# Copies of spill tiles by SP's DMAs or by ScalarE and VectorE, in a two-layer graph network on one core

## The chip, the core and the metric
The kernel runs on one core of a Trainium2 chip. The metric is the device time of one execution in microseconds, lower is better. The engines are TensorE (PE: matrix products), VectorE (DVE), ScalarE (ACT), GpSimd (POOL) and SyncE (SP), which here only issues DMAs. Each runs its own list of instructions in order; semaphores order the engines among each other. A DMA adds 16 to its semaphore when all of it has landed. SBUF is the on-chip memory with 128 partitions, PSUM holds what TensorE writes, and DRAM is the device memory outside of the core.

## The reference
There are 6,250 nodes with 128 features and 106,250 edges, sorted by destination: 50,000 random pairs both ways, and a loop at each node. Node features pass through a layer norm and a ReLU and then through three rounds over the edges:

```
h = relu(layernorm(x))
h = relu(segment_mean((h @ W1.T + b1)[src], dst))          # first round
x = x + segment_mean((h @ W2.T + b2)[src], dst)            # second round
h = relu(layernorm(x))
m = relu([h[src], emb[type]] @ msg_W.T + msg_b)            # third round
x = x + layernorm(h + segment_mean(m, dst) @ upd_W.T + upd_b) * g + b
```

## The kernel before
**Layout.** Nodes are cut into 49 tiles of 128. Edges are cut into 104 groups of 1,024; four groups make a block. The first 18 blocks (15 in the third pass) are summed with sorted edges, the remaining groups by gathering rows with GpSimd's indirect DMAs. Within a block the 4,096 edges are sorted by the tile of their source: a bucket for each of the 49 source tiles, with at most 128 edges each, and 3 more buckets for what spills over. The 52 buckets are cut into 8 units (`UNITS`: four of 7 buckets, four of 6). The destinations of a block lie in a window of 256 nodes.

**First pass (layer 0), for each block b and unit u.** VectorE writes two one-hot matrices of the unit (`make_hots`, line 2025 and following): `from_hot`, edges by source node in the tile, and `dst_hot`, edges by destination in the window. Both have three slots, used in turn by the running unit number n = 8b + u; in the trace the slots of `dst_hot` are named dst_hot, dst_hot and src_in_all, those of `from_hot` src_hot, src_hot and from_hot_end. TensorE multiplies the two into counts, the near matrix (`near_build`). ScalarE takes the counts out of PSUM in two halves (`near`, line 1296) and once more as bytes (`near_bytes`, line 1301). TensorE multiplies near with the table `htab2` of node features, which is held as a top and a rest part (`near_add`). SP stores near_bytes to `near_tab` in DRAM (`store_near`, line 806), for the second pass, and for odd u below block 15 also the `dst_hot` of that unit to `dst_tab` (`store_dst`, line 813), for the third. Before VectorE may write a slot of `dst_hot` again, three units later, it waits until that store has landed (`dst_stored`, line 2038). The same engines sort the next block's edges between the units, and GpSimd gathers rows for the groups that have no block.

**Spill tiles.** The three spill buckets of a block belong to source tiles of the block's own neighbourhood: three tiles of `htab2` from `first_tile[4b]` on. TensorE's program has fixed addresses, so these three tiles, 128 x 768 numbers of 4 bytes, are copied to a fixed place first, from an address in a register that is loaded from `first_tile`. In the first pass the place is `spilled_first`. ScalarE copies it in `near_of` at unit 5 of each block (lines 1287 to 1292), and TensorE waits for it at bucket 49, in unit 7 (line 1481).

**Second pass (layer 1).** Two blocks are done as a pair in 16 units of 4 or 3 buckets. SP loads near_tab back, five units ahead, into a ring of six slots (`load_near`, line 834). ScalarE widens the bytes in two halves a unit (`widen`, line 1329), and TensorE multiplies them with `htab2` (`loaded_unit`). Unit 15 of each pair uses the spill tiles of both blocks: `spilled0` for the first, `spilled1` and `spilled2` (2 tiles and 1) for the second. VectorE copies them at unit 11 of the pair (`copy_spills`, line 2546, called at line 2602). GpSimd gathers rows at the same time, 8 DMAs for each group, and adds of finished windows, layer norms and stores of finished nodes run in between. At the end of unit 7 of the first pair SP also stores `group_types` and loads all of x into `xres` again (lines 855 to 857).

**Order.** Each engine's program is unrolled, so the order of the code is the order of issue. On SP the first pass runs for each unit: dst_tab store (odd u), near_tab store, code stores (u = 2). The second runs: early stores, one near load, at one place the load of x. A wait of SP holds everything behind it in SP's list.

Of the kernel before, what the change touches and what calls it, by code (L numbers as in the profile page):

```python
# [28 lines left out]
GROUPS_STEP = 4  # L29
# [6 lines left out]
def gnn_program(nc, N, x, src, dst, first_dst, etype_cols, etype, W1T, b1, W2T, b2, embT, msgWT, msg_b,  # L36
                updWT, upd_b, ln_g, ln_b, out):
    fp32 = mybir.dt.float32
# [11 lines left out]
    SPILL = 3  # L50
# [51 lines left out]
    with ctx:  # L102
# [598 lines left out]
        def _(sp):  # L701
# [100 lines left out]
            def store_near(b, u):  # L802
# [3 lines left out]
                sp.dma_start(near_tab[b, :, UNITS[u][0]:UNITS[u][-1] + 1, :].rearrange("p j f -> p (j f)"),  # L806
                             near_bytes[n % 2][:, 0:len(UNITS[u]) * WIN_B]).then_inc(near_stored[n % 2], 16)

            def store_dst(b, u):

                n = b * U + u
                sp.wait_ge(hots_ready, n + 1)
                sp.dma_start(dst_tab[b, :, UNITS[u][0]:UNITS[u][-1] + 1, :], dst_hot[n % 3][:, 0:len(UNITS[u]), :])\
                    .then_inc(dst_stored[n % 3], 16)
# [24 lines left out]
            for layer in range(LAYERS):  # L839
                def step(b, first):  # L840
                    c = Count(sp, layer, b, first)
                    for u in range(U):
                        if layer == 0:
                            if b < STORED and u % 2:
                                store_dst(b, u)
                            store_near(b, u)
                            if u == 2 and b < STORED:
                                store_codes(b, b + 1)
                            continue
                        if layer == 1:  # L850
                            early_stores(b * U + u)
                            if b * U + u > 0:
                                load_near(b * U + u + RING - 1)
                            if first and u == U - 1:
                                sp.wait_ge(rows_laid, 2)
                                sp.dma_start(group_types, types_row[:, :]).then_inc(edges_in, 16)
                                sp.dma_start(xres, x_v).then_inc(rows_in, 16)
                            continue
                        early_out(b * U + u)
                        if u >= 2 or not first:  # L860
                            sp.wait_ge(src_hot_ready, c.unit(u - 2, since=2))
                            load_unit(b, u)
                        if b * U + u >= 3 and u % 2 == 0:
                            load_dst(b * U + u - 1)
                        k = group_at(2, b * U + u + 1)
                        if k is not None:
                            if k >= 2:
                                sp.wait_ge(types_hot_ready[(k - 2) % 4], (k - 2) // 4 + 1)
                            load_types(types_in[k % 2], FIRST[2] + k, types_loaded[k % 4])
# [206 lines left out]
        def _(act):  # L1076
# [200 lines left out]
            def near_of(n):  # L1277

                slot, m = n % NEAR_SLOTS, len(UNITS[n % U])
                if n == 0:  # L1280
                    for h in range(2):
                        act.wait_ge(rest_h[h], STEPS)
                    for k in range(ROW_SLOTS):
                        act.wait_ge(rows_stored[k], 32 * len(range(k, STEPS, ROW_SLOTS)))
                if n >= NEAR_SLOTS:
                    act.wait_ge(unit_summed, n - NEAR_SLOTS + 1)
                if n % U == 5:
                    act.wait_ge(digits_ready, 1)
                    act.wait_ge(unit_summed, n // U * U)
                    first = act.value_load(first_tile[0:1, bass.ds(n // U * GROUPS_STEP, 1)], min_val=0, max_val=TILES - SPILL)  # L1290
                    nc.scalar.activation(spilled_first[:, :, :, :], htab2[:, bass.ds(first, SPILL), :, :], ACT.Copy)\
                        .then_inc(spill_copied, 1)
                for h, (at, most) in enumerate(NEAR_HALVES):
                    own = min(most, m - at)
                    act.wait_ge(near_built, 2 * n + h + 1)
                    nc.scalar.activation(near[slot][:, at:at + own, :], near_ps[h][:, 0:own, :], ACT.Copy)\  # L1296
                        .then_inc(near_made, 1)
                act.wait_ge(near_made, 2 * n + 2)
                if n >= 2:
                    act.wait_ge(near_stored[n % 2], 16 * (n // 2))  # L1300
                nc.scalar.activation(near_bytes[n % 2][:, 0:m * WIN_B], near[slot][:, 0:m, :].bitcast(fp32).rearrange("p j f -> p (j f)"), ACT.Copy)\  # L1301
                    .then_inc(bytes_made, 1)
# [92 lines left out]
        def _(pe):  # L1395
# [75 lines left out]
            def near_add(n, h):  # L1471
# [6 lines left out]
                for j in range(at, min(at + most, len(UNITS[u]))):  # L1478
                    t = UNITS[u][j]
                    if t == TILES:  # L1480
                        pe.wait_ge(spill_copied, b + 1)
                    last = wide_sum(bsum_ps[0][b % 2], htab2[:, t, :, :] if t < TILES else spilled_first[:, t - TILES, :, :],
                                    near[n % NEAR_SLOTS][:, j, :], t == 0, t == BUCKETS - 1)
                if h == 1:
# [61 lines left out]
            for layer in range(LAYERS):  # L1546
# [36 lines left out]
                def loaded_unit(n):  # L1583
# [5 lines left out]
                    if pair == 0 and s < PAIR - 1:  # L1589
                        pe.wait_ge(rest_made, [v for v in range(NV) if PAIR_UNITS[s][-1] in tiles_of(v)][0] + 1)  # L1590
                    if PAIR_UNITS[s][-1] >= TILES if n < PAIRED else s == U - 1:
                        pe.wait_ge(spills_copied, pair + 1)
                    if n < PAIRED and s == PAIR - 1:
                        pe.wait_ge(near_widened, 2 * n + 2)
                        for b in range(2):
# [171 lines left out]
        def _(dve):  # L1767
# [626 lines left out]
            for layer in range(LAYERS):  # L2394
# [59 lines left out]
                def main(b, first):  # L2454
# [88 lines left out]
                        if b == NB[0] - 1 and u >= 3:  # L2543
                            far_edges(u - 3)

                    def copy_spills(pair):

                        if pair == 0:
                            dve.wait_ge(edges_in, EDGE_LOADS + 32)
                        else:  # L2550
                            dve.wait_ge(unit_summed, OFF[1] * U + pair * PAIR)
                        for k in range(2 if 2 * pair + 1 < NB[1] else 1):
                            own = dve.value_load(first_tile[0:1, bass.ds((2 * pair + k) * GROUPS_STEP, 1)], min_val=0,
                                                 max_val=TILES - SPILL)
                            if k == 0:
                                last = V.tensor_copy(spilled[0][:, :, :, :], htab2[:, bass.ds(own, SPILL), :, :])
                            else:
                                V.tensor_copy(spilled[1][:, :, :, :], htab2[:, bass.ds(own, SPILL - 1), :, :])
                                last = V.tensor_copy(spilled[2][:, :, :, :], htab2[:, bass.ds(own + (SPILL - 1), 1), :, :])
                        last.then_inc(spills_copied, 1)  # L2560

                    for u in range(U):
                        at = b * U + u
                        hot_next, done = group_at(layer, at + 1), group_at(layer, at - behind)
# [33 lines left out]
                        if layer == 0:  # L2598
                            sort_step(u)
                        if layer == 1:  # L2600
                            if at % PAIR == min(11, (LAST[1] - 1 - at // PAIR * PAIR) // 2):
                                copy_spills(at // PAIR)
                            if at in (16, 17):
                                types_of_rows(at - 16)
                            early_rows(at)
# [175 lines left out]
```

## Time and profile before

| | us |
|---|---|
| median of 3 runs | 1538.27 (1536.66 to 1545.77) |
| profiled execution | 1539.62, its span 1537.3 |
| busy PE / PE weight load / DVE / ACT / POOL | 1311.4 / 1205.0 / 1149.7 / 1198.5 / 1079.7 |
| first pass | from about 40 to 600 |
| second pass | from about 620 to 975 |
| third pass | from about 1005 to 1537 |

The profile is one execution. In its views an engine's name with q (SPq, ACTq, DVEq) stands for that engine's sequencer, which loads registers and issues DMAs; such instructions count as no busy time. A square bracket behind an instruction in the timeline is the idle time of its engine just before it, with what ended it. A view of waits adds these up by the line that waited and the line that ended the wait.

### The profile page before, as it was taken

Reading aid. Unit: us, or ns where it says so; the run is one execution under the profiler, and the core shown is the slowest. Engines: PE = TensorE matmul, PEld = TensorE weight load, DVE = VectorE, ACT = ScalarE, POOL = GpSimd, SP = SyncE. Lnnn points to the kernel's source line nnn. Section 1 sums busy time; section 2 is a strip of 40 time slices with the busy share of each in tenths; the row PEclk is TensorE's granted clock in tenths of the full one; section 3 lists DMA queues with packets and bytes.
Section 4 is the critical chain, followed back from the end, with each engine's and each line's share of the span. In section 5 each row is a group of like instructions: output and inputs, shape, how many; then the busy total and the mean of one; then the engine's idle time right before and its main releaser. Section 6 shows DMA issues by size and latency. Waiting matters only on the chain.

```text
span 1537.3 us, 35034 instructions
## 1 busy us (share of the span) xinstructions
PE 1311.4 (85%) x13033; PEld 1205.0 (78%) x13033; DVE 1149.7 (75%) x2404; ACT 1198.5 (78%) x1397; POOL 1079.7 (70%) x1015
## 2 busy tenths in 40 slices
PE   0489889888988988789899899689999999999992
PEld 0388878787887888577777777589999999999992
DVE  7899989898999987524344434577788888877875
ACT  6589988888898997768688788567777877877773
POOL 4767767788777772677777777277777777777771
PEclk9999999999999999899999999899999999999997
DMA  7244444444444334675556556688878887877771
GB/s 181 86 144 141 163 147 135 137 157 146 141 153 151 123 103 130 179 201 142 170 144 184 167 173 172 203 219 236 231 228 230 248 243 220 240 231 217 239 211 56
DMA packets 191400, 269.87 MB, mean 176 GB/s; under 512 B 29416, under 2 KB 149896, under 8 KB 191224
## 3 DMA queue, kind: packets, MB, share of 16 engines
q1 hardware_dynamic: 163576, 210.86, 44.0%
q0 software_dynamic: 27648, 56.68, 14.3%
q8 instruction: 108, 1.77, 0.5%
q14 instruction: 68, 0.56, 0.1%
HBM read 190.99 MB, written 76.44 MB: 174 GB/s over the span
## 4 chain that ended last, share of the span: by engine, by line
PE 26%; DVE 21%; POOL 19%; issue 16%; ACT 8%; DMA 6%; DVEq 3%; SPq 0%; ACTq 0%; POOLq 0%
PE banks L1397 26%; POOL rows_all L1011 18%; DVE region_b L1876 3%; DMA rows_all<-table,src_all 3%; DVE dst_hot L1876 3%; ACT near L1296 2%; ACT near_wide L1329 2%; DMA dst_slots<-dst_tab 2%; DVE src_hot L1876 2%; DVE hot L1876 1%; DVE region_b L1910 1%; DVEq L2398 1%; DVE src_in_all L1876 1%; ACT region_b L1107 1%; DVEq L1955 1%
## 5 line engine op out<-in xcount | busy, mean ns | idle before, releaser
L1011 POOL DMA_INDIRECT rows_all<-table,src_all x864 | 1026.5, 1188 | 354.0 <-issue 271.5
L1329 ACT ACTIVATE near_wide<-near_in 128x1024 fp32r<-128x1024 uint8 (+1 forms) x288 | 238.1, 886 | 69.9 <-PE banks L1397 61.9
L1296 ACT ACTIVATE near<-banks 128x1024 fp32r<-128x1024 f32 (+2 forms) x288 | 235.6, 854 | 69.8 <-PE banks L1397 67.6
L1397 PE MATMUL banks<-near,htab 128*128 128x256 f32 x1764 | 278.4, 297 | 0.0
L1397 PE MATMUL banks<-near_wide,htab 128*128 128x512 f32 x882 | 230.7, 411 | 14.5 <-ACT near_wide L1329 14.5
L1361 ACT ACTIVATE dst_wide<-dst_slots 128x1792 fp32r<-128x1792 bf16 (+1 forms) x120 | 190.4, 1586 | 65.8 <-DMA dst_slots<-dst_tab 45.8
L1397 PEld LDWEIGHTS banks<-near,htab 128*128 128x128 f32 x1764 | 230.4, 193 | 3.4
L1301 ACT ACTIVATE near_bytes<-near 128x1792 uint8<-128x1792 f32 (+1 forms) x144 | 229.2, 1591 | 4.6
L1397 PE MATMUL banks<-hot,rows_all 128*128 128x128 f32 x1728 | 215.4, 279 | 14.8 <-DMA rows_all<-table,src_all 14.8
L1397 PEld LDWEIGHTS banks<-hot,rows_all 128*128 128x128 f32 x1728 | 207.4, 195 | 19.2 <-issue 17.6
L1397 PEld LDWEIGHTS banks<-near_wide,htab 128*128 128x128 f32 x882 | 162.8, 194 | 60.7 <-ACT near_wide L1329 25.1
L1397 PE MATMUL banks<-type_rows,region_b 128*128 128x128 bf16 x1132 | 198.9, 220 | 2.8 <-DVE region_b L2322 2.6
L1397 PE MATMUL banks<-htab,src_hot 128*128 128x128 bf16 (+1 forms) x2340 | 188.7, 220 | 2.3 <-DVE src_hot L2443 2.1
L2406 DVE TENSOR_TENSOR agg<-agg,banks 128x128 f32 (+1 forms) x159 | 51.8, 326 | 182.2 <-PE banks L1397 156.1
L1397 PEld LDWEIGHTS banks<-htab,src_hot 128*128 128x128 bf16 x2340 | 163.8, 98 | 5.1 <-DVE src_hot L2443 2.4
L2460 DVE SCALAR_TENSOR_TENSOR message_rest<-banks,message_top 128x896 fp32r<-128x896 f32 (+1 forms) x120 | 122.1, 1018 | 56.1 <-ACT message_top L1364 56.0
L1397 PE MATMUL banks<-dst_hot,src_hot 128*128 128x256 bf16 x624 | 102.2, 278 | 40.7 <-ACT near L1296 22.4
L1397 PE MATMUL banks<-dst_wide,message_top 128*128 128x256 f32 x780 | 122.7, 295 | 14.1 <-DVE agg L2406 9.4
L1364 ACT ACTIVATE message_top<-banks 128x896 fp32r<-128x896 f32 (+1 forms) x120 | 102.6, 855 | 39.1 <-PE banks L1397 37.6
L1397 PE MATMUL banks<-dst_wide,message_rest 128*128 128x256 f32 x780 | 117.1, 289 | 4.9 <-DVE message_rest L2460 4.8
L1397 PEld LDWEIGHTS banks<-dst_wide,message_top 128*128 128x128 f32 x780 | 100.9, 191 | 16.2 <-issue 13.1
L1397 PEld LDWEIGHTS banks<-dst_wide,message_rest 128*128 128x128 f32 x780 | 102.7, 193 | 8.8 <-DVE message_rest L2460 8.1
(236 smaller groups left out, 1957.5 us busy)
## 6 DMA issues: line engine op xcount, KB each, us to landing
near_in<-near_tab SPq DMA_DIRECT2D x108, 192.0 KB, 2.6
near_tab<-near_bytes SPq DMA_DIRECT2D x72, 224.0 KB
rows_all<-table,src_all POOLq DMA_INDIRECT x864
near_tab<-near_bytes SPq DMA_DIRECT2D x72, 192.0 KB
src_in_all<-src_tab SPq DMA_DIRECT2D x60, 224.0 KB
region_b<-type_tab SPq DMA_DIRECT2D x60, 224.0 KB
dst_slots<-dst_tab SPq DMA_DIRECT2D x30, 448.0 KB
src_in_all<-src_tab SPq DMA_DIRECT2D x60, 192.0 KB
```

What stands on the lines that cost most here:

```text
L1011: nc.gpsimd.indirect_dma_start(out=to[:, c, :], out_offset=None, in_=tab[layer], in_offset=bass.IndirectOffsetOnAxis(ap=cols[:, c:c + 1], ...
L1107: last = nc.scalar.activation(h_u[v][:, j, :], h_u[v][:, j, :], ACT.Relu, scale=has[:, t:t + 1])
L1296: nc.scalar.activation(near[slot][:, at:at + own, :], near_ps[h][:, 0:own, :], ACT.Copy)\
L1301: nc.scalar.activation(near_bytes[n % 2][:, 0:m * WIN_B], near[slot][:, 0:m, :].bitcast(fp32).rearrange("p j f -> p (j f)"), ACT.Copy)\
L1329: nc.scalar.activation(wide_piece(n, h), near_slot(n)[:, :, at:at + size, :].rearrange("p b j f -> p j b f"), ACT.Copy).then_inc(near_wide ...
L1361: nc.scalar.activation(dst_wide[u % 2][:, 0:m, :], dst_slots[u % 2][:, 0:m, :], ACT.Copy)\
L1364: nc.scalar.activation(message_top[u % 2][:, 0:m, :], message_ps[u % 2][:, 0:m, :], ACT.Relu)\
L1397: return nc.tensor.matmul(to, left, right, start=start, stop=stop)
L1876: return V.tensor_tensor(twos(to), twos(numbers), pairs.unsqueeze(2).broadcast_to([P, n, size // 2, 2]), op)
L1910: steps.done(V.tensor_tensor(to[:, :, 0:n], to[:, :, 0:n], from_[:, :, at:at + n], ALU.add))
L2406: V.tensor_tensor(agg[:, window], agg[:, window], ps, ALU.add).then_inc(added, 1)
L2460: V.scalar_tensor_tensor(out=message_rest[n % 2][:, 0:m, :], in0=message_ps[n % 2][:, 0:m, :], scalar=0.0, in1=message_top[n % 2][:, 0:m, ...
```

## The change
ScalarE's copy in the first pass and VectorE's three copies per pair in the second are taken out. SP does both with DMAs from SBUF to SBUF. In the first pass SP issues one DMA per block behind the near_tab store of unit 4; in the second it issues three per pair, at unit 9 of the pair. SP loads `first_tile` into a register for it. The semaphores count 16 for each DMA, so TensorE's waits have other numbers.

```diff
+            def first_of(b):
+
+                return sp.value_load(first_tile[0:1, bass.ds(b * GROUPS_STEP, 1)], min_val=0, max_val=TILES - SPILL)
+
+            def copy_spill_rows(b):
+
+                first = first_of(b)
+                if b == 0:
+                    sp.wait_ge(digits_ready, 1)
+                    for h in range(2):
+                        sp.wait_ge(rest_h[h], STEPS)
+                sp.wait_ge(unit_summed, b * U)
+                sp.dma_start(spilled_first[:, :, :, :].bitcast(fp32), htab2[:, bass.ds(first, SPILL), :, :].bitcast(fp32)).then_inc(spill_copied, 16)
+
+            def copy_pair_spills(pair):
+
+                firsts = [first_of(b) for b in range(2 * pair, min(2 * pair + 2, NB[1]))]
+                if pair == 0:
+                    sp.wait_ge(edges_in, EDGE_LOADS + 32)
+                    sp.wait_ge(rest_made, NV)
+                sp.wait_ge(unit_summed, OFF[1] * U + pair * PAIR)
+                sp.dma_start(spilled[0][:, :, :, :].bitcast(fp32), htab2[:, bass.ds(firsts[0], SPILL), :, :].bitcast(fp32)).then_inc(spills_copied, 16)
+                if len(firsts) > 1:
+                    sp.dma_start(spilled[1][:, :, :, :].bitcast(fp32), htab2[:, bass.ds(firsts[1], SPILL - 1), :, :].bitcast(fp32)).then_inc(spills_copied, 16)
+                    sp.dma_start(spilled[2][:, :, :, :].bitcast(fp32), htab2[:, bass.ds(firsts[1] + (SPILL - 1), 1), :, :].bitcast(fp32)).then_inc(spills_copied, 16)
...
                             store_near(b, u)
+                            if u == 4:
+                                copy_spill_rows(b)
...
+                            if (b * U + u) % PAIR == min(9, (LAST[1] - 1 - (b * U + u) // PAIR * PAIR) // 2):
+                                copy_pair_spills((b * U + u) // PAIR)
...
-                if n % U == 5:
-                    act.wait_ge(digits_ready, 1)
-                    act.wait_ge(unit_summed, n // U * U)
-                    first = act.value_load(first_tile[0:1, bass.ds(n // U * GROUPS_STEP, 1)], min_val=0, max_val=TILES - SPILL)
-                    nc.scalar.activation(spilled_first[:, :, :, :], htab2[:, bass.ds(first, SPILL), :, :], ACT.Copy)\
-                        .then_inc(spill_copied, 1)
...
-                        pe.wait_ge(spill_copied, b + 1)
+                        pe.wait_ge(spill_copied, 16 * (b + 1))
...
-                        pe.wait_ge(spills_copied, pair + 1)
+                        pe.wait_ge(spills_copied, 48 * (pair + 1) if 2 * pair + 1 < NB[1] else 48 * pair + 16)
...
-                    def copy_spills(pair):
...
-                            if k == 0:
-                                last = V.tensor_copy(spilled[0][:, :, :, :], htab2[:, bass.ds(own, SPILL), :, :])
-                            else:
-                                V.tensor_copy(spilled[1][:, :, :, :], htab2[:, bass.ds(own, SPILL - 1), :, :])
-                                last = V.tensor_copy(spilled[2][:, :, :, :], htab2[:, bass.ds(own + (SPILL - 1), 1), :, :])
...
-                            if at % PAIR == min(11, (LAST[1] - 1 - at // PAIR * PAIR) // 2):
-                                copy_spills(at // PAIR)
```

SP's list in the first pass, units 2 to 5 of block 0, before:

```order
L813 DMA dst_tab<-dst_hot_53 128x1792 [waits hots_ready]
L806 DMA near_tab<-near_bytes_58 128x1792 [waits bytes_made]
L806 DMA near_tab<-near_bytes_57 128x1536 [waits bytes_made]
L813 DMA dst_tab<-src_in_all 128x1536 [waits hots_ready]
L806 DMA near_tab<-near_bytes_58 128x1536 [waits bytes_made]
```

The same place in the changed kernel:

```order
L839 DMA dst_tab<-dst_hot_53 128x1792 [waits hots_ready]
L806 DMA near_tab<-near_bytes_58 128x1792 [waits bytes_made]
L806 DMA near_tab<-near_bytes_57 128x1536 [waits bytes_made]
L811 TENSOR_LOAD first_tile
L811 ISA x2
L821 ISA [waits rest_h1,unit_summed,rest_h0,digits_ready]
L821 DMA spilled_first<-htab_52 128x768
L839 DMA dst_tab<-src_in_all 128x1536 [waits hots_ready]
L806 DMA near_tab<-near_bytes_58 128x1536 [waits bytes_made]
```

Between the near_tab store of unit 4 and the dst_tab store of unit 5 there now stand a register load, the address of the copy and the copy itself. In later blocks the copy waits for unit_summed alone.

SP's list in the second pass, first pair, before (the place of the load of x):

```order
L856 DMA group_types<-types_row 104x1024 [waits rows_laid]
L857 DMA x_or_cnt<-in_x 128x49x128
L834 DMA near_in_70<-near_tab 128x2x768 [waits near_widened]
L834 DMA near_in_71<-near_tab 128x2x768 [waits near_widened]
L834 DMA near_in_72<-near_tab 128x2x768 [waits near_widened]
```

The same place in the changed kernel:

```order
L885 DMA x_or_cnt<-in_x 128x49x128
L860 DMA near_in_70<-near_tab 128x2x768 [waits near_widened]
L860 DMA near_in_71<-near_tab 128x2x768 [waits near_widened]
L811 TENSOR_LOAD first_tile
L811 ISA x2
L811 TENSOR_LOAD first_tile
L811 ISA x2
L830 ISA [waits unit_summed,rest_made,edges_in]
L830 DMA spilled_87<-htab_52 128x768
L832 ISA
L832 DMA spilled_88<-htab_52 128x512
L833 ISA
L833 DMA spilled_89<-htab_52 128x256
L860 DMA near_in_72<-near_tab 128x2x768 [waits near_widened]
```

The third load behind that of x, the one for unit 15 of the pair, now stands behind two register loads and three copies. The lists of TensorE and GpSimd have the same instructions as before.

## Rows read from the trace of the kernel before

**Rows 1.** Stretch table, first pass: busy us of each engine, clock, DMA share, GB/s.
```profile
80.00:590.00 510.00, 447.71 (x5051) 416.08 (x5049) 471.63 (x881) 452.56 (x461) 376.55 (x240) 1.00 0.42 139
```

**Rows 2.** VectorE's waits, 80 to 590: who waited <- for whom: us, times, longest.
```profile
DVE agg L2406 <- PE banks L1397: 6.3, 4, 1.8
DVE from_hot_end L1876 <- PE banks L1397: 2.0, 1, 2.0
DVE from_hot_end L1876 <- DMA dst_tab<-src_in_all: 1.8, 3, 1.1
DVE src_hot L1876 <- DMA dst_tab<-dst_hot: 1.7, 3, 1.0
```

**Rows 3.** Line 1291 and TensorE's reads (line 1397): duration ns min/median/max, first and last start.
```profile
L1291 ACT ACTIVATE spilled_first<-htab x18: 826/827/831, 86.2 to 587.4; 128x768 fp32r x18
...
L1397 PEld LDWEIGHTS banks<-near,spilled_first x108: 187/190/192, 94.9 to 597.3; 128*128 128x128 f32 x108
```

**Rows 4.** The chain of waits in the first pass: start, length, what.
```profile
146.57 0.83 ACT spilled_first L1291
```

**Rows 5.** Timeline of VectorE, where it waits for TensorE.
```profile
203.48 0.29 DVE L2406 TENSOR_TENSOR agg<-agg,banks 128x128 f32 x1 [1.40 <-PE banks L1397]
...
356.92 0.29 DVE L2406 TENSOR_TENSOR agg<-agg,banks 128x128 f32 x1 [1.66 <-PE banks L1397]
```

**Rows 6.** Chain of waits from 298.8, then VectorE's timeline at two stores' landings.
```profile
299.17 3.44 DMA dst_tab<-dst_hot
...
302.69 0.63 DVE L1876 TENSOR_TENSOR src_hot<-columns_b,slot_src 128x896 bf16<-128x896 bf16 x1 [1.00 <-DMA dst_tab<-dst_hot]
...
509.67 0.62 DVE L1876 TENSOR_TENSOR src_hot<-columns_b,slot_src 128x896 bf16<-128x896 bf16 x1 [0.55 <-DMA dst_tab<-dst_hot]
```

**Rows 7.** Timeline, first and last of 15 stores, and the first one's hot matrix.
```profile
86.30 0.44 SPq L813 DMA_DIRECT2D dst_tab<-src_in_all  x1
...
90.41 0.63 DVE L1876 TENSOR_TENSOR from_hot_end<-columns_b,slot_src 128x896 bf16<-128x896 bf16 x1
...
506.47 0.43 SPq L813 DMA_DIRECT2D dst_tab<-dst_hot  x1
```

**Rows 8.** Line 813, the dst_tab stores: issue ns min/median/max, and the landing.
```profile
L813 SPq DMA_DIRECT2D dst_tab<-dst_hot x38: 350/432/1219, 93.2 to 506.5; - x38
...
DMA to landing us min/median/max: 2.5/2.9/3.6
```

**Rows 9.** Line 931, a register load on SP, with the branch that follows.
```profile
L931 SPq TENSOR_LOAD <-flag x1: 284/284/284, 1498.9 to 1498.9; - x1
...
L931 SPq COMPARE_BRANCH  x1: 45/45/45, 1499.5 to 1499.5; - x1
```

**Rows 10.** Stretch table, columns as in rows 1.
```profile
329.00:332.00 3.00, 1.52 (x15) 1.31 (x14) 3.00 (x6) 2.97 (x6) 3.00 (x1) 1.00 0.61 219
...
656.00:660.00 4.00, 0.91 (x6) 0.94 (x7) 0.00 (x0) 0.00 (x0) 3.03 (x4) 0.94 1.06 297
```

**Rows 11.** Second pass: VectorE's first copy by its line, GpSimd's timeline beside two sets.
```profile
L2556 DVE CAST spilled<-htab x9: 547/561/760, 650.6 to 956.2; 128x768 fp32r x9
...
650.70 1.29 POOL L1011 DMA_INDIRECT rows_all<-table,src_all  x1 [0.30 <-issue]
...
693.91 0.99 POOL L1011 DMA_INDIRECT rows_all<-table,src_all  x1 [0.30 <-issue]
```

**Rows 12.** Second pass: SP's near loads, their landing, the waits of pair 0.
```profile
L834 SPq DMA_DIRECT2D near_in<-near_tab x132: 359/360/12315, 641.2 to 957.7; - x132
DMA to landing us min/median/max: 2.4/2.7/5.6
...
660.71 2.53 ACT L1329 ACTIVATE near_wide<-near_in 128x1024 fp32r<-128x1024 uint8 x3 [7.75 <-DMA near_in<-near_tab]
665.95 1.66 PE L1397 MATMUL banks<-near_wide,spilled 128*128 128x256 f32 x12 [0.44 <-ACT near_wide L1329]
PE banks L1397 <- DMA rows_all<-table,src_all: 10.7, 6, 4.9
```

More of the change, by code:

```diff
@@ L2544, in sort_step @@
                             far_edges(u - 3)
-                    def copy_spills(pair):
-                        if pair == 0:
-                            dve.wait_ge(edges_in, EDGE_LOADS + 32)
-                        else:
[L2551 to L2554, printed above, removed]
-                            if k == 0:
-                                last = V.tensor_copy(spilled[0][:, :, :, :], htab2[:, bass.ds(own, SPILL), :, :])
-                            else:
-                                V.tensor_copy(spilled[1][:, :, :, :], htab2[:, bass.ds(own, SPILL - 1), :, :])
-                                last = V.tensor_copy(spilled[2][:, :, :, :], htab2[:, bass.ds(own + (SPILL - 1), 1), :, :])
-                        last.then_inc(spills_copied, 1)
                     for u in range(U):
```

## The prediction

> **What bounds the kernel now.** I read the stretch table first. Between 80 and 590 us, which is nearly the whole first pass, VectorE is busy for 471.63 of 510 us, ScalarE for 452.56 and TensorE for 447.71 [rows 1]. Three engines near 90% do not say which of them sets the pace, so the next view is VectorE's waits over the same 510 us. They are short: the two groups that end on TensorE make 8.3 us, and the two that end on a store to dst_tab make 3.5 us over 6 times [rows 2]. So VectorE hardly ever stands still in the first pass. Work taken from another engine can give back at most those 8.3 us, while anything that makes VectorE wait longer costs its full length. In the second pass the copies that go away run on VectorE, and I found none of the nine sets of three on the chain that ended last; there TensorE, GpSimd's gathers and ScalarE make up most of it.
>
> **First pass, what is removed.** 18 ScalarE copies of 827 ns each leave [rows 3], 14.9 us of ScalarE time. The chain of waits goes through the whole 0.83 us of such a copy in three of the 18 blocks, one of which is shown [rows 4]; in most others it runs through VectorE. The gain shows where VectorE waits for TensorE: 1.40 us at 203.48 and 1.66 us at 356.92 [rows 5]; nearly all the rest, the 2.0 us before a hot matrix among it [rows 2], comes after 560 us, in the tail from block 15 on, where dst_tab is no longer stored. I give the tail 1.5 us (two copies of 0.83, rounded down for what stands beside them) and keep the first two waits as room that absorbs a delay of VectorE: 3.1 us.
>
> **First pass, what is added and moved.** The copy goes into SP's list right behind the near_tab store of unit 4 and right ahead of the dst_tab store of unit 5. The question is who waits for that second store. Line 2038 answers it: VectorE's hot matrices of the next block's unit 0 reuse the slot that this store reads. The trace shows how tight that is. In block 7 SP issues the dst_tab store at 299.17, the store lands 3.44 us later, and VectorE starts its hot matrix at 302.69 after standing still for 1.00 us; the same wait is 0.55 us in block 14 [rows 6]. There are 15 such pairs, from the store at 86.30 with the matrix at 90.41 to the store at 506.47 with the matrix at 509.67 [rows 7]. The 15 intervals add up to 54.7 us, 3.65 us on average. Stores of this line land after 2.9 us in the median, 3.6 at most [rows 8], and 0.08 us lies between landing and VectorE's start, so the mean slack is 3.65 - 2.9 - 0.08 = 0.67 us.
>
> How much later will this store land? SP now goes from one store to the next in 0.36 us. The only register load on SP in the trace starts at 1498.9, and the branch that needs it at 1499.5, so 0.6 us [rows 9]; a DMA's issue takes 432 ns [rows 8], and 0.04 us lies between two instructions of SP. Together the dst_tab store is issued 1.1 us later. Then come the queue and the DMA engines. The copy moves 128 x 3,072 B = 393 KB. In 329 to 332 us the engines moved 219 GB/s while 0.61 busy, 359 GB/s at full use [rows 10], so the copy takes 1.1 us. The next store is issued 0.45 us behind it and finds 0.65 us of it still ahead. Today it finds 0.19 us of the near_tab store (196 KB, 0.55 us, issued 0.36 ahead). That adds 0.46 us, and the landing moves by D = 1.6 us. The low end is 1.1 us, if transfers run side by side. The high end takes the slowest rate, 297 GB/s at 1.06 in 656 to 660 us [rows 10], with the whole copy ahead: 1.4 us, so D = 2.5. I take 1.6, since the near row is of the very moment.
>
> For copies that stay inside SBUF the Trainium skill (DMA: Bandwidth & Descriptors, "Where 436 GB/s comes from") says that the fabric's 435 GB/s is the limit and not HBM's side; the copy would then take 0.9 us, D would be 1.4 and the sum 3 us less. No transfer of this kind is in the trace.
>
> VectorE then stands still for D less its slack, 0.9 us on average; a little more in the sum, since slack beyond D in some blocks helps no other: 14 us over the 15 blocks. This repeats, as unit 4's near matrix (and so SP's place) is itself timed by VectorE's earlier work. Against it stand 3.1 us of waits that it swallows and the tail's 1.5 us. First pass: 14 - 3.1 - 1.5 = +9 us. TensorE reads the spill tiles from 94.9 us on, 8.6 us after the block's dst_tab store is issued [rows 3], which covers a landing of 3 to 4 us; without that cover each missing us would count.
>
> **Second pass.** VectorE loses 9 x (561 + 427 + 288) ns = 11.5 us (the first of the three in rows 11, the others by their lines 2558 and 2559). It waits for TensorE most of the time there, so I count nothing for it. SP gains 18 register loads and 27 copies, 3 for each of 9 pairs of blocks. From 675 us on, loads of near_in land within 2.4 to 5.6 us [rows 12], and SP issues them five units ahead; a unit takes 2.4 us (132 loads from 641.2 to 957.7, rows 12), so two register loads, three issues and 2.2 us of transfer stay covered in pairs 1 to 8. Pair 0 is different. Behind the load of all of x SP's issue is held for 12.3 us from 643.24, so that its next loads leave only from 655.6 on. ScalarE waits 7.75 us for near_in until 660.71, and TensorE starts on the spill tiles at 665.95 after 0.44 us of waiting [rows 12]. The new work, 1.2 us of register loads, 1.3 us of issue and 0.79 MB (2.2 us), now stands ahead of the last unit's load. That load was issued near 656.2 and had some 2.5 us to spare; of the 4.5 us I expect half hidden behind the held queue. Bounds: 0 and +2.5; I take +1. Second pass: +1 us.
>
> **Sum.** 1539.62 us for the profiled execution (span 1537.3), + 9 + 1 = 1549.6. The median of the runs is 1538.27, 1.35 less, so 1548.3 on that scale; I put it at 1549, since some stores will also be held in issue as the one of 1219 ns is [rows 8]. About 1% (15 us) is what a measurement of this kernel can tell from no change.
>
> **Rivals.**
> *The store is late by more (0.22).* D = 2.5: 15 x (2.5 - 0.67) = 27.5 us, less 5, plus 1 to 2: 1562. For it: this line's issue already takes up to 1219 ns [rows 8] with two stores in a row, and there will be three. Against: the median is 432.
> *The store is not late, ScalarE's relief counts (0.18).* This ends on the other side. It decides if D stays under 0.7 us, for example since the engines have free time (0.42 busy, rows 1). Then the relief removes up to 1.40 + 1.66 us and 3 in the tail, 6 us: 1533. Against: the register load alone is 0.6 us. More than the 8.3 us of [rows 2] cannot come back, so even this is within 1%.
> *The gathers of the second pass land late (0.06).* Each pair adds 2.2 us of transfers; all nine on the path are 20 us: 1565. Against: TensorE waited for gathers for only 10.7 us in that pass [rows 12], most of it beside the load of x.
> *GpSimd gets faster (0.04).* Gather issues of 0.95 us stretch beside VectorE's copies, 1.29 us at 650.70 but 0.99 at 693.91 [rows 11]; over the nine pairs I read at most 2.4 us: the forecast less 2 us, 1547. The Trainium skill (SBUF — State Buffer, "SBUF: two separate sides") says that an fp32 copy on VectorE holds the port pair that GpSimd needs to write its descriptors, which would free GpSimd for all 11.5 us. By these two rows the trace bears it out in part at best.
> *Nothing moves (0.02).* Scheduling here is written out, so the change does what it says; 1538.
>
> **Numbers.** Forecast 0.48, at 1549. Its own range, for D from 1.1 to 2.1 us, is 1541 to 1557. With the late store and the relief taken in, the range is 1535 to 1564. Slower by over 1% (above 1553.7): most of the late store, 0.18, the gathers, 0.05, and a fifth of the forecast, 0.10, so 0.33. Faster by over 1%: 0.04, for what I have misread. Within 1%: 0.63.
>
> **What would show it.** In the first pass: VectorE waits for dst_tab stores of 10 to 17 us instead of 3.5, in most of the first 15 blocks, at the first hot matrix of a block; waits for TensorE shrink from 8.3 us; SP's step from the near_tab store to the dst_tab store grows from 0.36 to 1.4 to 1.5 us. In the second: ScalarE's wait for near_in in pair 0 stays near 8 us and TensorE's start on the spill tiles moves from 665.95 (taken from the pass's start) by 1 us. The prediction is wrong if dst_tab stores land as early against the next hot matrix as now, or if gather waits grow in the second pass.

## The result and the profile after

The changed kernel takes 1560.93 us (median of 4 runs, 1555.07 to 1563.22) against 1537.74 us beside it. The ratio is 1.0141, with a 95% interval of 1.0113 to 1.0169: slower by 1.4%, some 22 us. The profiled execution took 1563.22 us, with a span of 1561.5.

The page's first part shows that VectorE and ScalarE have less to do, and yet the span is longer.

```profile
span 1561.5 us, 35037 instructions
PE 1320.4 (85%) x13033; PEld 1213.5 (78%) x13033; DVE 1137.0 (73%) x2377; ACT 1190.6 (76%) x1379; POOL 1065.6 (68%) x1015
```

VectorE lost 27 copies and 12.7 us, ScalarE 18 copies and 7.9 us of busy time. To find the place of the loss, a mark is wanted that both kernels have: TensorE's last read of a spill tile in the first pass and in the second. By the line of that tile (duration, then first and last start), the changed kernel has:

```profile
L1421 PEld LDWEIGHTS banks<-near,spilled_first x108: 187/190/192, 95.6 to 615.6; 128*128 128x128 f32 x108
```

Before, the last start was 597.3 [rows 3], so the first pass is 18.3 us longer. The same mark of the second pass is at 969.5 before and at 989.0 after, so 19.5 us late in all: the second pass has lost 1.2. The other 4.7 of the 24.2 us of span come after it, 3.7 of them in the third pass, whose code has not changed (more on that at the end).

VectorE's waits, 80 to 605 us of the changed kernel, are in the view of rows 2 (who waited <- for whom: us, times, longest):

```profile
DVE from_hot_end L1900 <- DMA dst_tab<-src_in_all: 11.6, 5, 4.0
DVE src_hot L1900 <- DMA dst_tab<-dst_hot: 10.9, 6, 2.6
DVE agg L2430 <- PE banks L1421: 7.6, 5, 1.8
DVE src_hot L1900 <- PE banks L1421: 3.8, 4, 1.6
```

Waits for dst_tab stores made 3.5 us before [rows 2] and make 22.5 us now. All 11 of them stand at the first hot matrix of a block, the place of rows 6. In three further blocks the same instruction waits and the wait is put down to TensorE (1.55, 0.70 and 1.36 us). There too it starts 3.2 us after the store's issue, as in the quickest of the 11, so I count these as the same wait: 14 of the 15 blocks that store dst_tab have it. Block 7, which stands in rows 6 for before, reads in the timeline now:

```profile
308.97 0.32 SPq L806 DMA_DIRECT2D near_tab<-near_bytes  x1
...
310.19 0.51 SPq L821 DMA_DIRECT2D spilled_first<-htab  x1
310.74 0.59 SPq L839 DMA_DIRECT2D dst_tab<-dst_hot  x1
...
313.94 0.62 DVE L1900 TENSOR_TENSOR src_hot<-columns_b,slot_src 128x896 bf16<-128x896 bf16 x1 [1.53 <-DMA dst_tab<-dst_hot]
```

SP's step from the near_tab store to the dst_tab store is 1.77 us; it was 0.36. It is 1.75 to 1.77 in 13 of the 15 blocks, 2.08 in block 0 and 2.22 in block 1. The parts of the step are in the views of lines 811 and 821, here for block 1 (119 to 121 us):

```profile
L811 SPq TENSOR_LOAD <-first_tile x1: 478/478/478, 119.1 to 119.1; - x1
L811 SPq FUSED_REGOPS  x1: 163/163/163, 120.1 to 120.1; - x1
L811 SPq SEQ_ASSERT  x1: 18/18/18, 120.3 to 120.3; - x1
...
L821 SPq FUSED_REGOPS  x1: 51/51/51, 120.3 to 120.3; - x1
L821 SPq DMA_DIRECT2D spilled_first<-htab x1: 505/505/505, 120.4 to 120.4; - x1
```

The copy's own landing was never the trouble. By its line it takes 2.7 us, and TensorE reads the tiles 7 us after its issue:

```profile
L821 SPq DMA_DIRECT2D spilled_first<-htab x18: 495/500/582, 88.4 to 607.6; - x18
...
DMA to landing us min/median/max: 2.6/2.7/3.2
```

### The profile page after: what moved, and what is told of

It reads as the page before. It is cut to its first block, busy times and chain, and to the rows that moved or that the text cites. A ratio compares the mean times of both kernels' runs of the same rounds, so it can differ in the third digit from the quotient of the medians.

```text
span 1561.5 us, 35037 instructions
## 1 busy us (share of the span) xinstructions
PE 1320.4 (85%) x13033; PEld 1213.5 (78%) x13033; DVE 1137.0 (73%) x2377; ACT 1190.6 (76%) x1379; POOL 1065.6 (68%) x1015
## 3 DMA queue, kind: packets, MB, share of 16 engines
q8 instruction: 107, 1.75, 0.5%
## 4 chain that ended last, share of the span: by engine, by line
PE 29%; DVE 20%; POOL 20%; issue 15%; DMA 7%; ACT 6%; DVEq 2%; SPq 1%; POOLq 0%; ACTq 0%
PE banks L1421 29%; POOL rows_all L1041 19%; DMA rows_all<-table,src_all 3%; DVE region_b L1900 3%; ACT near_wide L1353 2%; DVE dst_hot L1900 2%; DVE region_b L1934 1%; DVE src_hot L1900 1%; DMA dst_tab<-dst_hot 1%; DMA dst_tab<-src_in_all 1%; DVE src_in_all L1900 1%; DVEq L2422 1%; ACT near L1320 1%; ACT near_bytes L1325 1%; DVE hot L1900 1%
## 5 line engine op out<-in xcount | busy, mean ns | idle before, releaser
L1041 POOL DMA_INDIRECT rows_all<-table,src_all x864 | 1012.3, 1172 | 391.6 <-issue 271.7
L1421 PE MATMUL banks<-near,htab 128*128 128x256 f32 x1764 | 281.6, 299 | 0.0
L1421 PE MATMUL banks<-hot,rows_all 128*128 128x128 f32 x1728 | 219.2, 282 | 12.9 <-DMA rows_all<-table,src_all 12.9
L1421 PEld LDWEIGHTS banks<-hot,rows_all 128*128 128x128 f32 x1728 | 211.8, 198 | 17.2 <-issue 15.5
```

What stands on the lines that cost most here:

```text
L1041: nc.gpsimd.indirect_dma_start(out=to[:, c, :], out_offset=None, in_=tab[layer], in_offset=bass.IndirectOffsetOnAxis(ap=cols[:, c:c + 1], ...
L1421: return nc.tensor.matmul(to, left, right, start=start, stop=stop)
```

## The experiments

My theory: the first pass's copy delays the dst_tab store behind it in SP's list, and VectorE, which sets that pass's pace, waits for that store. Rivals: the loss comes from the second pass or from the bytes anywhere; and ScalarE's relief hides a larger loss or gain. Times are medians against the kernel before on the same chip (the median beside each call was 1537.97, 1539.88 and 1538.88 us). The ratio is not the quotient of the two medians, and the two can differ by 0.1%, or 2 us. "First pass" is the mark above, of the profiled execution, against 597.3. It is one execution, and in the kernel with the second pass alone changed it reads +1.9, so differences of 2 us in it say nothing.

| kernel | us | ratio, 95% interval | first pass |
|---|---|---|---|
| changed kernel | 1560.93 | 1.0141 (1.0113 to 1.0169) | +18.3 |
| first pass only | 1559.68 | 1.0143 (1.0122 to 1.0165) | +20.8 |
| second pass only | 1539.33 | 1.0005 (0.9990 to 1.0021) | +1.9 |
| copy behind the dst_tab store | 1539.47 | 1.0009 (0.9993 to 1.0026) | -0.5 |
| register load early | 1553.42 | 1.0112 (1.0092 to 1.0132) | +11.6 |
| register load only | 1541.12 | 1.0003 (0.9985 to 1.0021) | -1.4 |
| behind the store, first pass only | 1539.55 | 1.0000 (0.9980 to 1.0019) | -2.2 |
| no copy in the first pass | 1537.84 | 0.9989 (0.9971 to 1.0006) | -3.2 |
| few bytes ahead | 1541.77 | 1.0015 (0.9997 to 1.0033) | +0.8 |
| copy in ScalarE's queue | 1544.44 | 1.0033 (1.0012 to 1.0054) | +7.9 |
| copy as two DMAs | 1568.22 | 1.0197 (1.0157 to 1.0238) | +25.9 |

### The two halves of the change

The first pass alone (the second pass's copies are VectorE's again):

```diff
-                            if (b * U + u) % PAIR == min(9, (LAST[1] - 1 - (b * U + u) // PAIR * PAIR) // 2):
-                                copy_pair_spills((b * U + u) // PAIR)
+                            if at % PAIR == min(11, (LAST[1] - 1 - at // PAIR * PAIR) // 2):
+                                copy_spills(at // PAIR)
```

> Only the first pass is changed (SP copies there; VectorE copies in the second pass as before). Theory (the dst_tab store of unit 5 comes too late for VectorE): nearly the whole loss is here, +19 us against the kernel before, with 20 us or more of VectorE waits for dst_tab stores. Rival (the extra transfers of the second pass, its gathers or pair 0, carry the loss): no more than +10 us.

Measured: ratio 1.0143, as much as the whole change. VectorE waits for dst_tab stores for 23.2 us in this kernel:

```profile
DVE src_hot L1898 <- DMA dst_tab<-dst_hot: 13.2, 6, 3.8
...
DVE from_hot_end L1898 <- DMA dst_tab<-src_in_all: 10.0, 5, 3.3
```

The second pass alone (ScalarE's copy is back in the first pass):

```diff
-                            if u == 4:
-                                copy_spill_rows(b)
...
+                if n % U == 5:
+                    act.wait_ge(digits_ready, 1)
+                    act.wait_ge(unit_summed, n // U * U)
+                    first = act.value_load(first_tile[0:1, bass.ds(n // U * GROUPS_STEP, 1)], min_val=0, max_val=TILES - SPILL)
+                    nc.scalar.activation(spilled_first[:, :, :, :], htab2[:, bass.ds(first, SPILL), :, :], ACT.Copy)\
+                        .then_inc(spill_copied, 1)
```

> Only the second pass is changed (ScalarE copies in the first pass as before). Theory: +1 us, from the near load of unit 15 of pair 0, and nothing in the first pass. Rival (transfers in the second pass cost more, and the third pass is moved too): +5 us or more. Rival (GpSimd gets faster without VectorE's copies): -2 us or lower, with the gather issues shorter.

Measured: 1.0005, between -1.5 and +3.2 us, so +1 cannot be told from nothing, and +5 and -2 are excluded. GpSimd's gathers are what a third rival would have seen faster. The stretch table of the gathers alone (fifth number: GpSimd) over 330 us of the second pass, first before, then with VectorE's copies gone:

```profile
640.00:970.00 330.00, 61.50 (x482) 59.92 (x483) 0.00 (x0) 0.00 (x0) 249.35 (x243) 0.98 0.60 171
```
```profile
642.00:972.00 330.00, 61.88 (x482) 60.52 (x483) 0.00 (x0) 0.00 (x0) 248.66 (x243) 0.98 0.66 192
```

The same number of gathers takes 0.7 us less. The two halves add up within the noise; the loss is in the first pass.

### The copy behind the store

```diff
-                            store_near(b, u)
-                            if u == 4:
-                                copy_spill_rows(b)
+                            if u == 5:
+                                copy_spill_rows(b)
+                            store_near(b, u)
```

Since the dst_tab store stands just ahead of these lines, the copy now follows it by one place in SP's list. The bytes, the register load and the number of DMAs are those of the changed kernel.

> The change with one edit: SP issues the first pass's copy at unit 5, behind the dst_tab store of unit 5 and ahead of the near_tab store of unit 5. Theory: the store is as early as before, VectorE's waits for dst_tab stores fall back to about 3.5 us, and the time to that of the kernel before or lower by up to 6 us, since ScalarE's 18 copies are gone (1532 to 1539 us). Rival (the bytes themselves compete with the stores, wherever the copy stands): the loss stays at 10 us or more.

Measured: 1.0009. The waits of VectorE are those of the kernel before:

```profile
DVE src_hot L1900 <- DMA dst_tab<-dst_hot: 1.7, 2, 1.2
...
DVE from_hot_end L1900 <- DMA dst_tab<-src_in_all: 1.4, 2, 0.8
```

One swap of two DMAs gives back some 20 us. What is left of the change against the kernel before is too small to be told (-1.1 to +4.0 us): with the copy behind the store, nobody waits for what it holds up. The same with the second pass as before, the kernel that could have been faster than both:

> The first pass's copy by SP behind the dst_tab store of unit 5, the second pass as before (VectorE copies). Theory: no late store, and ScalarE's relief finds VectorE as the limit, so within 2 us of the kernel before (1536 to 1539). Rival (the relief shows once the second pass's +1 is gone): -3 us or lower, faster than both kernels.

Measured: 1.0000, between -3.1 and +2.9 us. So the relief of ScalarE is not seen. How much it could bring is asked directly; here ScalarE copies in block 0 only, and blocks 1 to 17 use block 0's tiles:

```diff
-                if n % U == 5:
+                if n == 5:
...
-                        pe.wait_ge(spill_copied, b + 1)
+                        pe.wait_ge(spill_copied, 1)
```

> The kernel before with ScalarE's copy only in block 0: the other 17 blocks use the spill tiles of block 0, and nobody copies instead. This is the most that taking the copy off ScalarE can bring. Theory (VectorE sets the first pass's pace): at most 3 us faster. Rival (as I had reckoned the relief): 5 to 8 us faster; if ScalarE set the pace, 12 us or more.

Measured: 0.9989, between 4.5 us faster and 0.9 slower. The middle is under the 3 us of the theory, which the interval does not prove; 5 to 8 us are excluded. 14 us of ScalarE's work are worth about 2 at the end, and no place for the first pass's copy can give more than that.

### What in the copy delays the store

Three parts stand ahead of the store: the register load, the copy's issue, and its bytes. First the load alone is taken off the path, to where SP waits anyway:

```diff
+                            if u == 4:
+                                first = first_of(b)
                             store_near(b, u)
                             if u == 4:
-                                copy_spill_rows(b)
+                                copy_spill_rows(b, first)
```

> The change with one edit: SP loads the register ahead of the near_tab store of unit 4, while it waits for ScalarE anyway; the copy stays where it is. Theory with the trace of the changed kernel: of the 1.85 us by which the dst_tab store is issued late, the register load is 1.2 to 1.3, the rest is the copy's issue; the store lands 0.55 + 0.5 us late instead of 2.3, so VectorE waits some 8 us in all and the loss falls to 3 to 8 us. Rival (the copy's bytes ahead in the queue are what delays the landing): the loss stays at 15 us or more.

Measured: 1553.42 us, 15 us above the kernel before and 7.5 below the changed one by the medians, 17 and 4.5 by the ratios. VectorE's waits for dst_tab stores fell from 22.5 to 16.5 us. The expected 3 to 8 us were missed, and the rival's bound was met. In block 7 of this kernel:

```profile
303.22 0.32 SPq L806 DMA_DIRECT2D near_tab<-near_bytes  x1
303.68 0.50 SPq L820 DMA_DIRECT2D spilled_first<-htab  x1
304.23 0.59 SPq L838 DMA_DIRECT2D dst_tab<-dst_hot  x1
...
308.14 0.63 DVE L1901 TENSOR_TENSOR src_hot<-columns_b,slot_src 128x896 bf16<-128x896 bf16 x1 [1.49 <-DMA dst_tab<-dst_hot]
```

The store is issued 0.76 us earlier against the near_tab store than in the changed kernel (step 1.01, not 1.77). Yet VectorE starts 3.91 us after the issue, not 3.20. Over the 15 blocks this interval grew from 3.59 to 4.06 us. That fits a store that finds more of the copy's bytes ahead of it the sooner it follows; the next kernel tests it. I had kept the landing's delay at 0.5 us. I had also taken the step of block 1 for that of all blocks: 1.85 us late with 1.2 us of register load, where most have 1.40 and 0.75.

Only 64 of the 3,072 bytes of each partition stay ahead of the store:

```diff
+                            if u == 5:
+                                copy_spill_rows(b, first, FEW, SPILL * 2 * F)
                             store_near(b, u)
                             if u == 4:
-                                copy_spill_rows(b, first)
+                                copy_spill_rows(b, first, 0, FEW)
```

> As the changed kernel with the early load (1553.4 us), but of the copy only 64 bytes a partition go ahead of the dst_tab store of unit 5, as a DMA of their own; the other 3,008 go in a second DMA behind it. SP's step stays about 1.0 us. Theory (the bytes ahead in the queue delay the landing by about 1 us, SP's issue by 0.65): the store is late by 0.65 us only, under the mean slack, so VectorE's waits for dst_tab fall from 16 us to 4 to 6 us, and the loss against the kernel before is 1 to 5 us, second pass included. Rival (one more DMA ahead is what costs, whatever its size): the loss stays at 10 us or more.

Measured: 1.0015, some 2 us above the kernel before (-0.5 to +5.1). SP's step is 1.01 us as in the last kernel, and the waits for dst_tab fall from 16.5 to 5.8 us:

```profile
DVE src_hot L1907 <- DMA dst_tab<-dst_hot: 3.4, 5, 1.7
DVE from_hot_end L1907 <- DMA dst_tab<-src_in_all: 2.4, 4, 0.9
```

With the issue in place and the bytes behind the store, 13 of the 15 us go. The issue alone nearly fits in the slack. So does the register load alone, in a kernel that loads the value and uses it for nothing:

```diff
                             store_near(b, u)
+                            if u == 4:
+                                first_of(b)
```

> The kernel before, with one thing added: SP loads the register between the near_tab store of unit 4 and the dst_tab store of unit 5, and uses it for nothing (ScalarE and VectorE copy as before). In the changed kernel and the one with the early load SP's step between the two stores was 1.77 and 1.01 us, so the load is 0.75 us. Theory: with a mean slack of 0.67 us that differs by block, 0.75 us leaves VectorE some 4 us of waits, part of them swallowed: +1 to +4 us. Rival (the load on SP costs little and bytes are all): within 1 us of the kernel before.

Measured: 1.0003, or +0.5 us with an interval of -2.3 to +3.2; the two expectations are not told apart by the time. By the trace the rival is nearer: VectorE waits 3.6 us for dst_tab stores, as before, though SP's step is 1.11 us:

```profile
DVE from_hot_end L1904 <- DMA dst_tab<-src_in_all: 2.2, 2, 1.6
DVE src_hot L1904 <- DMA dst_tab<-dst_hot: 1.4, 4, 0.5
```

Block 7 shows where the 0.75 us went:

```profile
297.26 0.32 SPq L806 DMA_DIRECT2D near_tab<-near_bytes  x1
298.37 0.32 SPq L839 DMA_DIRECT2D dst_tab<-dst_hot  x1
...
301.09 0.62 DVE L1904 TENSOR_TENSOR src_hot<-columns_b,slot_src 128x896 bf16<-128x896 bf16 x1 [0.40 <-DMA dst_tab<-dst_hot]
```

VectorE's hot matrix starts 2.72 us after the store's issue, and it was 3.52 us before [rows 6]. In both traces the landing of this block's store and of four others like it can be read: 3.02 us on average before, 2.43 here. So 0.59 of the 0.75 us comes back in the landing. By the prediction's reckoning only 0.19 us of the near_tab store stood ahead of the dst_tab store, so its bytes explain no more than a third of this; the rest is open. A late issue and bytes ahead are thus not a plain sum.

Is it the place in SP's queue, or the DMA engines' time? Here ScalarE issues the same copy as soon as unit 4's bytes are made, which is also what SP's near_tab store waits for:

```diff
-                            if u == 4:
-                                copy_spill_rows(b)
...
+                if n % U == 5:
+                    act.wait_ge(digits_ready, 1)
+                    act.wait_ge(unit_summed, n // U * U)
+                    first = act.value_load(first_tile[0:1, bass.ds(n // U * GROUPS_STEP, 1)], min_val=0, max_val=TILES - SPILL)
+                    act.wait_ge(bytes_made, n)
+                    act.dma_start(spilled_first[:, :, :, :].bitcast(fp32), htab2[:, bass.ds(first, SPILL), :, :].bitcast(fp32)).then_inc(spill_copied, 16)
```

> The first pass's copy is the same DMA at the same time (behind the bytes of unit 4), but ScalarE issues it, in its own queue; SP goes from the near_tab store to the dst_tab store in 0.36 us again. If the bytes delayed the dst_tab store by standing ahead of it in SP's queue, it now lands as early as before, and the time is that of the kernel before plus 0 to 2 us. Rival (the copy's bytes take the DMA engines' time wherever they are queued): the store lands up to 1.0 us late, more than the mean slack of 0.67, VectorE waits 6 to 10 us for dst_tab stores, and the time is 3 to 8 us above the kernel before.

Measured: 1.0033, +5 us, as the rival had it. In block 7 (the timelines of SP and ScalarE put together) the copy is issued between SP's two stores, 0.28 us ahead of the dst_tab store; in the kernel with the early load it was 0.55:

```profile
301.00 0.32 SPq L806 DMA_DIRECT2D near_tab<-near_bytes  x1
301.08 0.53 ACTq L1320 DMA_DIRECT2D spilled_first<-htab  x1
301.36 0.43 SPq L839 DMA_DIRECT2D dst_tab<-dst_hot  x1
```

The dst_tab store is issued as early as before the change, and still VectorE waits 10.5 us for such stores:

```profile
DVE src_hot L1904 <- DMA dst_tab<-dst_hot: 7.3, 7, 2.5
DVE from_hot_end L1904 <- DMA dst_tab<-src_in_all: 3.2, 3, 1.7
```

So the same bytes, issued just ahead of the store, delay it from another queue too: the mean interval from the store's issue to VectorE's start is 4.26 us, against 3.65 before. How the DMA engines divide their time between the queues is not shown by this.

Last, the issue on SP is made longer, with the same bytes in two DMAs:

```diff
-                sp.dma_start(spilled_first[:, :, :, :].bitcast(fp32), htab2[:, bass.ds(first, SPILL), :, :].bitcast(fp32)).then_inc(spill_copied, 16)
+                sp.dma_start(spilled_first[:, 0:1, :, :].bitcast(fp32), htab2[:, bass.ds(first, 1), :, :].bitcast(fp32)).then_inc(spill_copied, 16)
+                sp.dma_start(spilled_first[:, 1:SPILL, :, :].bitcast(fp32), htab2[:, bass.ds(first + 1, SPILL - 1), :, :].bitcast(fp32)).then_inc(spill_copied, 16)
```

> The changed kernel with the first pass's copy in two DMAs (one tile and two tiles) at the same place: the same bytes, one issue of 0.55 us more ahead of the dst_tab store. Theory: in 14 of the 15 blocks VectorE waits already, so each 0.5 us goes to the end one to one: 6 to 8 us above the changed kernel, near 1567. Rival (the landing is set by the bytes and hides a later issue): within 2 us of the changed kernel.

Measured: 1568.22 us, 7.3 above the changed kernel by the medians. The two intervals overlap (1.0157 to 1.0238, and 1.0113 to 1.0169), but the trace says the same: the first pass's mark is 7.6 us later, and the waits for dst_tab rise from 22.5 to 31.1 us:

```profile
DVE src_hot L1901 <- DMA dst_tab<-dst_hot: 19.6, 8, 3.6
...
DVE from_hot_end L1901 <- DMA dst_tab<-src_in_all: 11.5, 5, 4.5
```

SP's step is 2.42 us in the middle block, 0.66 more than in the changed kernel, so some 10 us over 15 blocks, of which 7 to 9 reach the end. Where the slack is used up, most of SP's further time goes to the end.

## Why the prediction came out as it did

**The mechanism held, the size did not.** The store that comes late, the instruction that waits for it and the number of blocks were as said. The measured time lies inside the wide range, but outside the forecast's own 1541 to 1557. The forecast of +11 us was half of the +22, and 1560.93 is nearly the time that I gave the rival of the later store, 1562. That is luck of the number: that rival wanted a landing 2.5 us late, and it was less.

**The step that failed first is D, the time by which the store lands late, and in it SP's part.** I took 1.6 us:

| term | predicted | measured |
|---|---|---|
| register load on SP | 0.60 | 0.75 to 0.76 (step 1.11 against 0.36, 1.77 against 1.01), 1.2 in block 1 |
| issue of the copy with its address | 0.47 | 0.65 (step 1.01 against 0.36) |
| bytes ahead of the store | 0.46 | about 0.5 (the 14 waiting blocks start 3.58 us after the issue on average, less 0.08, against a mean landing of 3.02 for the five stores that can be read before) |
| D | 1.6 | 1.9 |

SP's part was 1.07 us by my terms and is 1.40. The load's row was right for what it showed [rows 9], a load with nothing that computes on its value but a branch. The copy's DMA with its register address takes 0.50 us and an address instruction; the fixed stores of rows 8 take 0.43. Small errors of one sign count here, because the slack of 0.67 us is taken off D: D rises by a fifth, D less slack by a third. The term of the bytes is the least sure. The changed kernel's trace shows no landing of these stores. In that of the first pass alone five can be read, 3.66 us on average, but 5.23 in block 1 and only 3.27 in the other four. The Trainium skill's 435 GB/s (DMA: Bandwidth & Descriptors, "Where 436 GB/s comes from") would have made D smaller, 1.4 by the prediction's estimate; the delay that the traces show is on the other side of my 1.6.

**The delay itself.** The waits at the hot matrix grew by 24 us (22.5 + 3.6 now, 1.00 + 0.59 + 0.55 before), not by 14. A D of 1.9 with the same sum gives some 19; the other 5 are in single blocks, 3.95 us in block 3 alone. That one is no accident of one execution: in block 3 VectorE starts 4.9 to 5.6 us after the store's issue in all four kernels with the whole copy ahead of it in SP's list, and 3.2 us before and with the copy behind the store. What makes this block worse than the others stays open.

**What was to swallow part of it did not.** I had 3.1 us of VectorE's waits for TensorE down as room. They are still there, at the same two places:

```profile
213.10 0.29 DVE L2430 TENSOR_TENSOR agg<-agg,banks 128x128 f32 x1 [1.66 <-PE banks L1421]
...
369.35 0.29 DVE L2430 TENSOR_TENSOR agg<-agg,banks 128x128 f32 x1 [1.66 <-PE banks L1421]
```

They were 1.40 and 1.66 [rows 5]. TensorE is itself behind VectorE, so it comes late with it; such a wait is no reserve against a delay of VectorE, which feeds TensorE. This is the second term that failed: room of 3.1 us, of which the trace shows nothing used. The first pass grew by 18.3 us, not 24. Of the 6 us between, 1.4 is the waits for other dst_tab stores, which are gone, and 1.25 the tail, where the wait of 2.01 is now 0.76 us, near the 1.5 I had given. The rest is sums without a cause: from 80 us to the mark VectorE's idle time, small gaps included, grew by 19.8 us and its busy time fell by 1.5.

**ScalarE's relief** is small, as said: 1.5 us by my sum, 1.7 us (-0.9 to 4.5) with the copy gone in 17 of 18 blocks. Its rival, at 6 us, was excluded.

**Second pass.** The pass lost 1.2 us by its marks, and +1 was forecast; both are within the noise, and its terms (1.2, 1.3 and 2.2) add up to 4.7, not the 4.5 of the text. In pair 0 the near load of unit 15 came late as expected. TensorE's start on the spill tiles, counted from the pass's first product, moved by 1.5 us. ScalarE waits for the load a second time, and TensorE's wait at the spill tiles goes from 0.44 [rows 12] to 1.06 us:

```profile
680.88 3.29 ACT L1353 ACTIVATE near_wide<-near_in 128x1024 fp32r<-128x1024 uint8 x4 [7.82 <-DMA near_in<-near_tab]
684.69 2.52 ACT L1353 ACTIVATE near_wide<-near_in 128x1024 fp32r<-128x1024 uint8 x3 [0.51 <-DMA near_in<-near_tab]
...
686.41 1.66 PE L1421 MATMUL banks<-near_wide,spilled 128*128 128x256 f32 x12 [1.06 <-ACT near_wide L1353]
```

The gathers did not suffer: TensorE's waits for them were 10.7 us before and 9.2 after, over 330 us of the pass each. And GpSimd's gathers won 0.7 us, not 11.5. By the Trainium skill's rule (SBUF — State Buffer, "SBUF: two separate sides"), an fp32 copy of VectorE keeps GpSimd from writing descriptors; the 0.7 us of this trace show little of that for 11.5 us of copies.

## What to carry to other kernels

Before a DMA is put into a queue's list, look at what stands right behind it, who waits for that, and by how little it is in time now: a mean slack of 0.67 us, read from issue and start times of one pair of lines, decided 22 us. A copy in a DMA brings a register load, an issue and its bytes; the load or the issue alone cost about 2 us or less, which is within the noise, the bytes alone 5 (from another queue), and all three together over 20. Work taken from an engine that is 90% busy is worth little while another engine, just as busy, hardly ever waits.

## What the runs showed that I had not expected

A dst_tab store that is issued 0.75 us later behind the near_tab store lands almost as early as before: 0.59 of the 0.75 us comes back, on average over five stores, and the bytes of the near_tab store account for 0.19 of it at most by the prediction's reckoning.

A register load on SP right behind a DMA's issue took 0.75 us of SP's time in most blocks but 1.2 in block 1, where the instruction on its value came 1.0 us after the load's start (119.1 to 120.1). In block 0 it came after 0.6.

The third pass is the same code in all these kernels, and its length in the profiled executions, from the first to the last product with type_rows, was between 502.5 us (copy in ScalarE's queue) and 516.9 us (second pass only); before it was 507.1. A difference of a few us between two spans can be this alone, which is why the first pass is compared by its own mark.
